# Five attention steps moved behind a mixture of experts, one PSUM bank for the down products, and a reordered head

## What was changed

- Before the experts the third batch (`B - 2`) now stops after step 6, with step 7's block transposed and copied; `LATER = 7` is the first step whose product comes later. Step 7's product is put in the drain of the experts, and steps 8 to 11 behind it, alternating with the last batch's scores 4 to 6. The batch's second half is added to `res` there too.
- All down products of the experts use `acc[0]`; `acc[1]` keeps the third batch's sums through the expert phase.
- Stores go out in the order in which the groups come back.
- In the head: 18 warm-up transposes in place of 28, the load of the second batch's x waits for the first batch's, the third group's transposes stand later on TensorE, and VectorE and ScalarE take some of their work in another order.

```diff
...
         def phase_e(first_half, second_half):
-            first_half(B - 1, True)
+            second_half(B - 2, B - 1)
+            first_half(B - 1, False)
             second_half(B - 1, None)
...
                 sp.dma_start(we_raw[:, e, :], w_gate_up[:, e, :]).then_inc(we_loaded[b], 16)
+            sp.wait_ge(x_group_loaded[1], 16)
             load_x(1)
...
                 sp.dma_start(expert_out[:, t, :], y_groups[g]).then_inc(y_back[g], 16)
-            for g in range(BG * (B - 1)):
+            for g in RETURN_ORDER[:BG * (B - 1)]:
                 if g < ON_POOL:
...
                     part(0, u)
-            for u in range(2):
-                group_statistics(u)
+            group_statistics(0)
+            dve.wait_ge(x_group_loaded[1], 16)
+            statistics(0, range(GT, BT))
+            for part in (statistics_2, statistics_3, statistics_4, statistics_5):
+                part(0, 1)
             normalize(0)
-            normalize(1)
             dve.wait_ge(ws_hi, 1)
...
                               ).then_inc(ws_split, 1)
+            normalize(1)
             xt_lo(0)
...
             statistics(1, range(BT))
-            for part in (statistics_2, statistics_3, statistics_4, statistics_5):
-                part(1)
+            statistics_2(1)
+            statistics_3(1)
             xt_lo(1)
+            statistics_4(1)
+            statistics_5(1)
             top_logit(0)
+            hidden(0, 0)
             normalize(2)
-            hidden(0, 0)
             to_score(0)
...
                 if first:
-                    for i in range(0 if b == 0 else EARLY_MAX, BT - 2):
+                    for i in range(BT - 2):
                         row_max(b, i)
-                        if b == 0 and i == 1:
+                        if i == 1:
                             add_shared(NG - 3)
-                        if b == 0 and i == GT:
+                        if i == GT:
                             add_shared(NG - 2)
-                        if b == 0 and i == GT + 1:
+                        if i == GT + 1:
                             add_shared(NG - 1)
+                if b == B - 1:
+                    add_attention(b - 1, 1)
+                    row_max(b, BT - 1)
+                    return
                 row_max(b, BT - 2)
...
                         add_returned(g)
+                if b == B - 2 and following is not None:
+                    for i in range(GT, BT - 1):
+                        row_max(following, i)
+                    return
                 sums(b)
...
             rows_lo(1, 1)
-            add_attention(B - 2, 1)
             phase_d(dve, step, drain, between)
...
             keep_qk(1)
+            gate(0, 1)
             keep_xt(2)
             score_tanh(1)
-            gate(0, 1)
             for g in range(2, NG - 2):
...
                 if first:
-                    for i in range(GT + 1 if b == 0 else 0):
+                    for i in range(GT + 1):
                         exp(b, i)
...
                         keep_pt(b, n)
-                        if b == B - 1:
-                            exp(b, GT + n)
-                        elif n < GT - 1:
+                        if n < GT - 1:
                             exp(b, GT + n + 1)
+                elif b == B - 1:
+                    keep_pt(b, 0)
+                    keep_pt(b, 1)
+                    exp(b, BT - 1)
+                    keep_pt(b, 2)
+                    keep_pt(b, 3)
                 else:
...
             def second_half(b, following):
+                if b == B - 2 and following is None:
+                    for n in range(GT + 1, LATER + 1):
+                        keep_pt(b, n)
+                    rows_hi(0, 0)
+                    rows_hi(1, 1)
+                    return
+                if b == B - 2:
+                    keep_pt(b, LATER + 1)
+                    for n in range(LATER + 2, STEPS):
+                        keep_pt(b, n)
+                        exp(following, GT + n - LATER - 2)
+                    return
                 if following is not None:
...
                         split_q_hi(following, 1)
-                    if b == B - 2 and n == STEPS - 2:
-                        rows_hi(0, 0)
-                if b == B - 2:
-                    rows_hi(1, 1)
             def between(p):
...
                 n = used(p)
-                act.copy(flat(y[r][:, 0:n, :]), acc[q][:, 0:n * P]).then_inc(y_ready, 1)
+                act.copy(flat(y[r][:, 0:n, :]), acc[0][:, 0:n * P]).then_inc(y_ready, 1)
             def step(p, q, sent, r=None):
...
             pe.wait_ge(const_made, 2)
-            warm_up(28)
+            warm_up(18)
             pe.wait_ge(ws_loaded, 16)
...
             project_qk(1)
-            transpose_x(2)
             gate_up(0, 1)
+            gate_up(1, 0, lambda: transpose_x(2))
             for g in range(2, NG - 2):
...
                 project_qk(g)
-                gate_up(g - 1, 0)
+                if g > 2:
+                    gate_up(g - 1, 0)
                 transpose_x(g + 1)
...
                 pe.wait_ge(pt_ready, FIRST + b * STEPS + max(n - 1, 0))
-                if b == B - 1 and n == 0:
+                if b == B - 2 and n == LATER + 1:
                     pe.wait_ge(xel_ready, NP)
-                if b == B - 1 and n == 1:
+                if b == B - 2 and n == LATER + 2:
                     pe.wait_ge(eht_ready, NP)
...
                     pe.wait_ge(ranks_used, 1)
-                if first and b:
-                    scores(b, GT)
+                if b == B - 1:
                     transposes(b, 0)
-                    scores(b, GT + 1)
-                    transposes(b, 1)
-                    weigh(b, 0)
-                    scores(b, GT + 2)
-                    scores(b, GT + 3)
-                    for n in range(1, GT):
+                    for n in range(GT):
                         transposes(b, n + 1)
...
             def second_half(b, following):
+                if b == B - 2 and following is None:
+                    for n in range(GT, LATER):
+                        transposes(b, n + 1)
+                        if n == LATER - 1:
+                            transpose_rows(0, 0)
+                        weigh(b, n)
+                    transpose_rows(1, 1)
+                    return
+                if b == B - 2:
+                    for n in range(LATER, STEPS):
+                        if n + 1 < STEPS:
+                            transposes(b, n + 1)
+                        if n > LATER:
+                            weigh(b, n)
+                        if n < LATER + 3:
+                            scores(following, GT + n - LATER)
+                    scores(following, BT - 1)
+                    return
                 for n in range(GT, STEPS):
...
                         scores(following, n - GT - 1)
-                    if b == B - 2 and n == STEPS - 2:
-                        transpose_rows(0, 0)
                     weigh(b, n)
-                    if b == B - 2 and n == STEPS - 2:
-                        transpose_rows(1, 1)
                     if following is not None and n == GT + 1:
...
                 pe.wait_ge(y_ready, p)
-                if isinstance(p, int) and p < 2:
-                    pe.wait_ge(att_added[q], FIRST + B - 1)
+                if isinstance(p, int) and p == 0:
+                    pe.wait_ge(att_added[0], FIRST + B - 1)
                 for v in range(used(p)):
                     for c in range(FC):
-                        last = pe.matmul(acc[q][:, v * P:(v + 1) * P], eht[q][:, v, c, :],
+                        last = pe.matmul(acc[0][:, v * P:(v + 1) * P], eht[q][:, v, c, :],
                                          flat(wed[:, bass.ds(e[v], 1), c * P:(c + 1) * P]), start=c == 0,
...
                     scores(B - 1, 3)
+                    weigh(B - 2, LATER)
             phase_d(pe, step, drain)
...
 ON_POOL = 3
-EARLY_MAX = 4
+LATER = 7
 FLY = 4
 FIRST = 1

...
```

## The computation

```python
def reference(x, w_q, w_k, w_v1, w_v2, w_router, gate_up_proj, down_proj, w_gate, w_up, w_down):
    xn = layernorm(x)                                    # x: (4, 1024, 128)
    # attention, one head of 64
    scores = (xn @ w_q) @ (xn @ w_k).T * 64 ** -0.5      # by batch, causal
    att = softmax(where(causal, scores, -inf)) @ (xn @ w_v1 @ w_v2)
    # experts: 16, top 1, hidden 256
    t = xn.reshape(-1, 128)
    logits = t @ w_router.T
    s = sigmoid(logits) * one_hot(argmax(logits), 16)
    gate, up = split(einsum('eth,ehf->etf', s.T[:, :, None] * t, gate_up_proj), 2)
    expert = einsum('etf,efh->eth', up * silu(gate), down_proj).sum(axis=0)
    shared = silu(t @ w_gate.T) * (t @ w_up.T) @ w_down.T
    return x + att + (shared + expert).reshape(x.shape)
```

## Baseline

| | |
|---|---|
| time, median of 3 runs | 224.92 us |
| profiled execution, its own time | 227.52 us |
| profiled execution, span | 225.7 us |
| TensorE (PE) busy | 209.6 us (93%) |
| VectorE (DVE), ScalarE (ACT), GpSimd (POOL) busy | 150.0, 128.3, 151.0 us |
| granted TensorE clock, mean | 0.997 of full speed |
| TensorE share of the chain that ended last | 84% |
| TensorE busy in 110-120, 120-130, 200-210, 210-220 us | 9.97, 8.98, 6.59, 8.94 of 10 us |
| DMA busy share in the same stretches | 0.25, 0.18, 0.05, 1.02 |

### Profiler output for the unedited kernel

One profiled execution on the slowest core, in us unless ns is written; L12 is line 12 of the kernel. 1 busy time (PEld: TensorE's weight loads), 2 busy tenths in 40 slices (PEclk: granted clock), 3 DMA queues, 4 the chain that ended last, 5 costly groups with the idle time before them and its releaser, 6 DMA issues.

```text
span 225.7 us, 4981 instructions
## 1 busy us (share of the span) xinstructions
PE 209.6 (93%) x1416; PEld 182.7 (81%) x1417; DVE 150.0 (66%) x355; ACT 128.3 (57%) x305; POOL 151.0 (67%) x279
## 2 busy tenths in 40 slices
PE   4999999999999999989999899999999999976894
PEld 4878998988787898879899597898998988754693
DVE  3879869879777578889740655775666665633682
ACT  2376877876467756847765634543444444545641
POOL 3456783940388898888850137998988889886240
PEclk9999999999999999999999999999999999999998
DMA  6999999991064117213620322123222322000896
GB/s 161 312 383 301 228 237 195 139 318 78 4 159 110 47 38 181 77 38 98 171 74 0 74 59 74 55 78 90 68 78 78 94 72 62 29 3 0 244 322 182
DMA packets 26950, 28.29 MB, mean 125 GB/s; under 512 B 2579, under 2 KB 23066, under 8 KB 26288
## 3 DMA queue, kind: packets, MB, share of 16 engines
q1 hardware_dynamic: 24400, 23.77, 41.9%
q0 software_dynamic: 2528, 4.24, 6.0%
HBM read 14.28 MB, written 10.50 MB: 110 GB/s over the span
## 4 chain that ended last, share of the span: by engine, by line
PE 84%; DVE 5%; issue 5%; ACT 3%; DMA 1%; POOL 1%; POOLq 0%; ACTq 0%
PE acc L1322 10%; PE acc L1410 10%; PE big L1142 8%; PE big L1144 7%; PE big L1143 7%; PE acc L1202 7%; PE mid L1303 6%; PE mid L1399 6%; PE big L1287 4%; PE big L1290 4%; PE mid L1152 3%; PE big L1322 2%; PE mid L1269 2%; PE mid L1172 2%; ACT prob L1034 2%
## 5 line engine op out<-in xcount | busy, mean ns | idle before, releaser
L513 POOL DMA_INDIRECT y_rows<-y,ids x47 | 47.1, 1002 | 12.2 <-issue 7.9
L461 POOL DMA_INDIRECT scratch<-rows,slot x32 | 35.1, 1096 | 17.8 <-DVE slot L737 12.7
L1322 PE MATMUL acc<-vr_all,pt 128*128 128x128 f32 x246 | 35.4, 278 | 0.6 <-issue 0.4
L1046 ACT COPY pt<-mid 128x512 f32<-128x512 f32 (+3 forms) x48 | 22.9, 476 | 19.1 <-PE mid L1303 14.5
L1322 PEld LDWEIGHTS acc<-vr_all,pt 128*128 128x128 f32 x246 | 31.5, 192 | 2.0 <-issue 1.6
L874 DVE COPY eht<-mid 128x512 f32<-128x512 f32 (+1 forms) x24 | 16.3, 680 | 25.2 <-PE mid L1399 18.5
L787 DVE TENSOR_REDUCE negmax<-big 128x1 f32<-128x128 f32 (+7 forms) x32 | 24.0, 754 | 13.4 <-PE big L1290 8.2
L1108 ACT COPY y<-acc 128x256 f32<-128x256 f32 (+1 forms) x24 | 8.8, 367 | 38.3 <-PE acc L1410 21.2
L1034 ACT ACTIVATE prob<-big,negmax 128x128 f32<-128x128 f32 (+7 forms) x32 | 23.8, 743 | 10.7 <-DVE negmax L787 6.7
L1410 PEld LDWEIGHTS acc<-wed,eht 128*128 128x128 f32 x188 | 24.4, 191 | 5.0 <-issue 3.3
L1410 PE MATMUL acc<-wed,eht 128*128 x188 | 25.3, 277 | 2.0 <-DVE eht L874 2.0
(11 more groups left out here) (143 smaller groups left out, 470.3 us busy)
## 6 DMA issues: line engine op xcount, KB each, us to landing
we_raw<-w_gate_up SPq DMA_DIRECT2D x4, 1024.0 KB, 9.9
scratch<-blank SPq DMA_DIRECT2D x1, 3120.0 KB, 28.1
xe<-scratch SPq DMA_DIRECT2D x24, 130.0 KB
q_raw<-qk_all SPq DMA_DIRECT2D x8, 256.0 KB
k_raw<-qk_all SPq DMA_DIRECT2D x8, 256.0 KB
wed<-w_down SPq DMA_DIRECT2D x1, 2048.0 KB, 31.3
expert_out<-y_rows SPq DMA_DIRECT2D x8, 256.0 KB, 4.6
out<-res SPq DMA_DIRECT2D x7, 256.0 KB, 3.8
```

Of the source, the lines that this page charges most:

```text
L461: pool.indirect_dma_start(scratch, bass.IndirectOffsetOnAxis(ap=slot[:, t:t + 1], axis=0), rows[:, t, :], None).then_inc(row_sent[t % FLY] ...
L513: pool.indirect_dma_start(y_rows, bass.IndirectOffsetOnAxis(ap=ids[:, t:t + 1], axis=0), y[p % NY][:, t % 2, :], None, bounds_check=NT * P ...
L1322: last = pe.matmul(weighed(b, g, r), pt[n % 2][:, cols], v, start=kb == 0 and (r == 0 or own_bank), stop=True, skip_group_check=True)
```

## A guess before measuring

The prediction took TensorE to bound the kernel where the change acts. From 224.9 us it subtracted 3.4 for the moved steps and 1.5 for the head, giving 220.0 us, range 217.4 to 223.2.

## On the chip

New time over old: 0.9745, so faster.

The kernel takes 219.84 us after the change (median of 4 runs, 219.22 to 220.09), against 225.28 us of the kernel before in the same comparison (4 runs, 224.81 to 225.80): ratio 0.9745, 95% interval 0.972 to 0.977. The forecast was 220.0 us.

The account below looks back on a forecast made before the run.

Parts of the forecast that it names:

- The way into the experts, 4.6 us: Before the experts: with five steps moved behind them, the experts, their scatters and the gather come 4.6 us earlier.
- the expert rows have landed by then: Before the experts: rows are transposed at about 118.3 us, already landed, since GpSimd copies their ids at 118.17.
- The work behind the experts is not free: Behind the experts: about 3.3 us of moved work fills TensorE's wait, but five ScalarE copies among exponentials give back 1.2 us.
- The head, 1.5 us: In the head: held-back x load, ten fewer warm-up transposes and reordering save 1.5 us, passed on by gapless TensorE.
- 3.4 for the move: Before and behind the experts: moving the five steps gains 4.6 us, gives back 1.2, 3.4 us net.
- The way to a slower kernel: At the end: stalls and five copies stretch scores, maxima and exponentials by over 6 us, giving 226 us; slower 0.06.
- One bank for the down products costs nothing: In the experts: down products in one bank cost nothing, since each already waits for the copy before it.

## Afterwards

### Why the prediction was right, and where it was not

The main cause of the gain: five attention steps no longer stand between the last token scatter and the experts. The experts, their scatters and the gather behind them (the reading back of their results) start some 4 us earlier, and the moved work costs nothing that the times show where it now stands, because TensorE had slack there. In two traces with nothing moved its last product ends 1.4 and 2.4 us ahead of the last stores' issue, while VectorE adds what the gather brings; with five steps moved it ends 0.13 us ahead (without the new head) and 0.02 us ahead (with it). The number that shows the gain: with only the five steps moved the kernel took 220.73 us, against 225.53 us with the same single bank and store order and nothing moved, 4.8 us; and with some 1.5 us of the moved TensorE work left out again it took 219.88 us, against 219.84 us with it.

The time was right, 220.0 us forecast and 219.84 measured, within the range; but two of its terms were off, in opposite directions, and that the sum came this close is in part luck.

- **The way into the experts, 4.6 us: held.** Without the new head the first expert product came 4.32 us earlier than in the kernel with nothing moved (119.63 and 123.95 us). The step "the expert rows have landed by then" failed by little: TensorE now waits for them, 0.20 us in that trace and 0.68 us in the trace after the change. Where it waits, GpSimd's scatters, and what follows them to the rows' landing, bound this place. With three steps moved in place of five TensorE doesn't wait, and the kernel takes 221.65 us, 1.81 more: the last two steps still pay. No run moved more than five.
- **"The work behind the experts is not free", 1.2 us given back: wrong.** Nothing was given back that the times show: 4.6 to 4.8 us gained by the move alone, 4.3 of them already at the first expert product. The prediction took TensorE's order of work and its chain of exponentials for what ends the old kernel. It read that from one execution, in which TensorE was last indeed (222.31 us, the last stores at 222.33), but behind stalls: VectorE's maximum of the last batch's sixth tile of scores waited 2.74 us there and 0.47 us in both other traces of the old end. In those TensorE's last product ends at 216.67 and 216.68 us, ahead of the last stores' issue at 219.06 and 218.10, for VectorE waits for gathered rows. The moved steps fell into that slack. They have used it up: after the change TensorE is last again, by its work (behind the last down product it waits 0.44 us in all), so more work moved there would probably not be free; no run shows it. The Trainium skill (Perfetto Trace Analysis, Optimization Strategy) says that in a kernel with several regimes the most-contended engine changes, and that interleaving the regimes can pay. The traces agree: in the first trace TensorE was busy 9.97 us of 10 ahead of the experts (110 to 120 us) with a DMA share of 0.25, and 6.59 us from 200 to 210 us, ahead of a stretch with a DMA share of 1.02 (210 to 220 us); the move took from the one and put into the other.
- **The head, 1.5 us: right in kind, twice too large.** Alone it took 224.71 us, 0.65 less than before with an interval that holds none; put on top of the move it took 0.89 (220.73 to 219.84 us). At one score product of the first batches five traces of the new head have 71.32 to 71.73 us and two of the old 72.27 and 72.42, so 0.5 to 1.1 us. The term was sized by a third trace of the old head, with 73.05 us, whose warm-up ended at 9.37 us, against 7.99 and 8.79 in the other two.
- **The sum.** 3.4 for the move was 4.6 to 4.8, 1.5 for the head was 0.65 to 0.9: 4.9 forecast from 224.92, 5.44 measured from 225.28. The errors of the two terms partly cancel; the 0.5 us that are left were met by a median before that is 0.4 us higher.
- **The way to a slower kernel** rested on a wait of 2.74 us of VectorE before a maximum, without a producer. Two traces of the same end have 0.47 us there. It belonged to the one execution. The way to the last exponential, with the five ScalarE copies now in it, grew by 0.4 us: from the last down product to its end lie 10.5 us after the change and 10.1 in those two traces, far from the 6 us that this rival needs.
- **One bank for the down products costs nothing: held.** With it alone 225.53 us against 225.36, and a pitch of 2.93 us for most expert steps, as in the other traces. The Trainium skill (Perfetto Trace Analysis, Matmuls) advises rotating independent products through banks, so that a copy overlaps the next products. Here nothing was lost, for each down product already waited for the copy of the one before it.

What stays open: whether bytes, packets or the order of requests fix the 16 us behind the gather's start. The DMA share there is 1.02 to 1.06 and the rate 280 to 347 GB/s. The Trainium skill (DMA: Bandwidth & Descriptors, Measured) has 341 GB/s for one load of 1 MB and 425 for 16 MB on a lone core; the 347 here, of loads and stores together, lie near the first, and the most that another trace here has over four microseconds of this stretch is 354 (with the moved work left out).

### What to carry to other kernels

When an engine is full before a phase and has waits behind it, ask what the end of the kernel follows. If it is a transfer that starts with the phase's last result, work that can be moved from ahead of the phase to beside that transfer is gained, within two limits: the engine that takes the work has slack there, and the next producer (here the scatters that feed the phase) isn't yet the one waited for. Here five steps reached both: TensorE's last product ends 0.02 us ahead of the last stores' issue, and TensorE waits 0.68 us for the expert rows. Before sizing a term by a wait in one trace, compare that execution's time with the median: here it was 2.6 us above the 224.92, and two terms were sized by stalls that other traces of the same code don't have.

### What was not expected of the hardware

- The time from the end of the last token scatter's instruction to the first issue of its reading back differs between traces of the same code: 1.5 us before (114.33 to 115.83), 2.6 us after (112.95 to 115.50), 1.5 to 2.6 in the others. Once TensorE waits there, as after the change, part of what a shorter head brings is lost in it.
- Stalls of up to about a microsecond on VectorE and ScalarE together, with no producer shown, appeared in one execution: in the first trace two expert steps took 3.48 and 3.55 us, where the traces after it have 2.92 to 2.96 at the same two steps.
- Leaving out some 1.5 us of TensorE's work, and then the bulk of three VectorE additions too, behind the last down product moved the time by 0.2 us or less, within the runs' spread.
